# A transformer block on eight cores: value products of two steps put side by side, a fourth buffer of exponentials, rings that run on

## The chip, the cores and the metric

The kernel runs on the eight cores of one Trainium2 chip. The batch of sixteen sequences is split over them, so every core works through two sequences of 1024 rows with all the weights, and the cores don't talk to each other. The time is that of the slowest core, in microseconds (us), as a median of several executions. Engines are TensorE (PE in the rows, its weight loads PEld), VectorE (DVE), ScalarE (ACT), GpSimd (POOL) and SyncE (SP), which here only starts DMAs.

## The reference

```python
x = x + layernorm(attention(layernorm(x), W_qkv, b_qkv, W_out, b_out))
x = x + layernorm(ffn(layernorm(x), W1, b1, W2, b2))

# attention: 16 heads of 16, causal
attn = softmax(where(causal, (q @ k.T) * 0.25, -inf))
out  = (attn @ v) @ W_out + b_out
# ffn: weights rounded to -1, 0, 1
Wq = clip(round(W / (mean(abs(W)) + 1e-5)), -1, 1)
out = relu(x @ Wq1.T + b1) @ Wq2.T + b2
```

x is (16, 1024, 256) in float32, W1 (1024, 256), W2 (256, 1024).

## The kernel before

**Segments.** The program is written out as four segments, "opening", "first", "last" and "closing". Each is one list of items in an order worked out (`OPENING`, and `PLAN` for the others), and each engine runs through the list and does its share of every item. Part A of a sequence (layer norm, q, k and v) lies in the segment before its part B (attention), and part C (output product, layer norms, feed-forward) in the segment after. So "first" holds B of sequence 0 and A of sequence 1, "last" B of sequence 1 and C of sequence 0, "closing" C of sequence 1. "last" also does the first output products of its own sequence.

**Part B** has 192 slots, which the time line of the segment is counted in. Four heads form a group g (0 to 3), and 512 query rows a chunk c (0 or 1); chunk 0 has 4 steps of 128 key rows and chunk 1 has 8 (`CHUNK_STEPS`; step s is 0 to 11). Each step takes four slots, one for each head: item `st` is one bf16 score product of up to 512 columns into a bank of `ring_a` (three banks), and ScalarE writes its exponential into `probs`, of which there are `PT` = 3 buffers, each of four heads by 512. The last four steps of a chunk lie on the diagonal: they are 512, 384, 256 and 128 columns wide, and GpSimd masks their 128 diagonal columns (item `mask`, L1004). Item `pv` is the value product of a step: eight float32 instructions, four heads beside each other in four column quarters of the array, accumulated in the bank `acc` over the steps of a chunk (L1378). It stands `PV_LAG` = 2 steps behind: after the fourth score product of step p of the segment (slot 4p + 3) comes the value product of step p - 2 (L302 to L310). ScalarE or VectorE copies `acc` to `oT` (`take`), TensorE transposes it (`ot`), VectorE divides.

**What is packed into the slots.** `PLAN` gives for each further piece of work the slots in which its items stand: `s`, score products ahead of time whose row maxima VectorE reduces (L1170) from `ring_d` (banks counted by `DR`; in "opening" and "first" the bank `facc` is the fourth); `split` and `nm`, which turn the maxima into three bf16 rows that a DMA of SP lays under the queries (`stack_max`, L879); q and k products `qk`, their lower parts `ql`; v; transposes; and the feed-forward part. Queries and keys are stacked by twelve DMAs and one of factors for each group and chunk, issued one after another on SP's queue (`stack`, L809 and L801). A stack begins when the score products of two groups before are through (a wait on `a_full`), for some groups when `ql` is done, and behind the `stack_max` that stands ahead of it on SP. The item `s` of that group and chunk waits for all of it.

**Feed-forward.** For a unit u of two times 128 hidden columns: `hid` (TensorE into `ring_a`), relu into `r` (L677), `h_hi` (a copy by GpSimd in "last", L689, by ScalarE in "closing"), `h_lo` (VectorE, L699), `ffn` (TensorE into `facc`, L1508). `r`, `h_hi` and `h_lo` have `RB` = `HB` = 3 buffers: relu of unit n waits for `h_lo` of unit n - RB, the copy of `h_hi` for both `ffn` products of unit n - HB.

**Rings.** `place` gives an item its bank by its number in the segment, from 0 at each segment's start. `free` and `wait_a_free` let the first items of a segment wait until every bank of the segment before is taken.

Of the kernel before, what the change touches and what calls it, by code (L numbers as in the profile page):

```python
# [66 lines left out]

QL_LAG = 3
# [31 lines left out]
DR, AR, PT, HB, RB, RQ = {"opening": 4, "first": 4, "last": 3, "closing": 3}, 3, 3, 3, 3, 2  # L100
# [91 lines left out]
def trip(name, units, chunks):  # L192
# [105 lines left out]
    for m in range(n_slots):  # L298
        if has_b:
# [58 lines left out]
def transformer_block(nc, x, w_qkv, b_qkv, w_out, b_out, w1, b1, w2, b2, out):  # L358
# [62 lines left out]

    COUNTED = ("d", "d_take", "a_claim", "a", "a_act", "a_dve", "hi", "ql", "ln_x", "ln_c")
# [4 lines left out]
    class Segment:  # L427
# [13 lines left out]
        def step(self, g, s):  # L441

            return self.ib * NG * NS + (self.steps[g, s] if g >= 0 else g * NS + s)

# [22 lines left out]
        def place(self, what, item, buffers):  # L467

            return self.index[what][item] % buffers
# [14 lines left out]
    with ctx:  # L484
# [51 lines left out]
        oT = sb("oT", [P, CH, BANK], F32)  # L536
# [9 lines left out]
        query_factors = oT[ROW_MAX:P, 0, 0:P // 2].bitcast(BF16)  # L546
# [76 lines left out]

        def ln_count(seg, ln, d, piece):
# [304 lines left out]
        def _(pool):  # L929
# [33 lines left out]
            def work(seg):  # L963
                for item in seg.items:
# [30 lines left out]
                    elif kind == "mask":  # L995
# [3 lines left out]
                        if kt >= CT * c:  # L999
                            off = P * kt - BANK * c  # L1000
                            diag = probs[seg.step(g, s) % PT][:, :, off:off + P]
# [41 lines left out]
        def _(act):  # L1043
            def work(seg):
                for item in seg.items:
# [21 lines left out]
                    elif kind == "st":  # L1067
# [41 lines left out]
                    elif kind == "take" and (seg.name, *key) not in VECTOR_TAKES:  # L1109
# [3 lines left out]
                        nc.scalar.activation(oT[:, c, :], acc[:, :], ACT.Copy).then_inc(o_taken, 1)  # L1113
# [11 lines left out]
        def _(dve):  # L1125

            def work(seg):
                for item in seg.items:
# [138 lines left out]
                    elif kind == "take" and (seg.name, *key) in VECTOR_TAKES:  # L1267
                        g, c = key
                        dve.wait_ge(pv_step, seg.step(g, CT * (c + 1) * (c + 2) // 2 - 1) + 1)
                        nc.vector.tensor_copy(oT[:, c, :], acc[:, :]).then_inc(o_taken, 1)  # L1270
# [42 lines left out]
        def _(pe):  # L1313
            pe.wait_ge(const_pool, N_CONST)

            def rows_product(bank, i, lhs_hi, lhs_lo, cols, w_hi, w_lo, f0, lo_taken):
# [223 lines left out]
```

## Time and profile before

| what | value |
|---|---|
| median of 3 runs | 424.49 us (423.97 to 425.68) |
| profiled execution | 424.79 us |
| its span on the slowest core (core 1) | 423.2 us |
| spans of the eight cores | 417.4 to 423.2 us |
| mean granted clock of TensorE on them | 0.973 to 0.988 |
| TensorE busy | 381.6 us, 90% |
| VectorE busy | 327.7 us, 77% |
| ScalarE busy | 267.6 us, 63% |
| GpSimd busy | 178.9 us, 42% |

The span runs from the first to the last instruction of a core. All times within it count from its start. A busy share is a mean over parts with different limits, so the stretches are looked at one by one. Matmuls are pipelined: in a timeline the length of a matmul row includes the way through the array, and what TensorE really spends is read from one start to the next. "Idle before" in brackets names what ended the wait. On core 1 score products of "first" begin at 53.6 us, those of "last" at 199.8, the last one stands at 366.8, and "closing" follows.

### The profile page before, as it was taken

How to read it: one execution, taken by the hardware profiler on the slowest of the kernel's cores; microseconds unless marked ns; L12 is line 12 of the kernel's file. 1: busy time of each engine (PE TensorE's matmuls, PEld its weight loads, DVE VectorE, ACT ScalarE, POOL GpSimd, SP SyncE). 2: the span in 40 equal slices, each digit the busy share in tenths (PEclk: the TensorE clock that was granted, in tenths of full speed). 3: DMA queues.
4: the chain of work that ended last, by engine and by line, in shares of the span. 5: the costliest groups of instructions: out<-in, count | busy, mean ns of one | idle time of the engine just before them, and what ended most of it. 6: DMA issues, size and time to landing. Idle time of an engine off the chain costs nothing.

```text
span 423.2 us, 10933 instructions; the slowest of 8 cores (417.4 to 423.2 us)
## 1 busy us (share of the span) xinstructions
PE 381.6 (90%) x2943; PEld 231.2 (55%) x2943; DVE 327.7 (77%) x705; ACT 267.6 (63%) x586; POOL 178.9 (42%) x274
## 2 busy tenths in 40 slices
PE   6678789999999999999998989999999998797991
PEld 6566444444346455433574445656666652287891
DVE  2969886899999768798878888898877856466663
ACT  1534047766977686686658875855666758648761
POOL 5790215286885624302215634114543335514342
PEclk9989969999999999999999999999999999998997
DMA  6753270022121002202230131024201000100011
GB/s 171 213 119 84 59 184 15 0 77 79 29 58 54 21 8 83 67 1 81 78 102 0 28 87 41 3 78 121 61 3 50 2 3 2 51 2 0 3 51 50
DMA packets 27826, 23.49 MB, mean 56 GB/s; under 512 B 6474, under 2 KB 27402, under 8 KB 27770
## 3 DMA queue, kind: packets, MB, share of 16 engines
q1 hardware_dynamic: 27418, 22.34, 18.8%
q8 instruction: 28, 0.46, 0.5%
q0 software_dynamic: 352, 0.46, 0.5%
q14 instruction: 28, 0.23, 0.2%
HBM read 7.74 MB, written 2.10 MB: 23 GB/s over the span
## 4 chain that ended last, share of the span: by engine, by line
PE 58%; DVE 11%; SPq 9%; issue 7%; POOL 6%; DMA 4%; ACT 4%; DVEq 0%; ACTq 0%; POOLq 0%
PE acc L1378 11%; PE ring_a L1362 11%; PE ring_d L1399 10%; SPq L809 8%; PE ring_a L1493 5%; PE facc L1508 5%; PE ring_d L1322 4%; DVE pm L1170 3%; DMA qst<-factors 3%; PE ring_d L1455 3%; DVE stats L1292 2%; PE facc L1399 2%; POOL rstd L1018 2%; PE ring_d L1439 2%; DMA bqk_col<-L_attn_b_qkv 2%
## 5 line engine op out<-in xcount | busy, mean ns | idle before, releaser
L1077 ACT ACTIVATE probs<-ring_a 128x512 f32<-128x512 f32 (+3 forms) x384 | 168.9, 493 | 83.7 <-PE ring_a L1362 82.3
L1170 DVE TENSOR_REDUCE pm<-ring_d 128x1 f32<-128x512 f32 (+3 forms) x256 | 157.6, 653 | 19.5 <-PE ring_d L1399 18.2
L1362 PE MATMUL ring_a<-qst,kst 99*128 99x512 bf16 (+3 forms) x384 | 120.2, 332 | 3.2 <-ACT probs L1077 2.7
L1399 PE MATMUL ring_d<-kst,qst 128*128 128x128 bf16 (+4 forms) x491 | 93.5, 276 | 9.5 <-DMA qst<-factors 3.3
L1004 POOL TENSOR_SCALAR_AFFINE_SELECT probs<-probs 128x512 f32<-128x512 f32 x64 | 42.3, 662 | 96.3 <-ACT probs L1077 95.4
L1378 PE MATMUL acc<-probs,v 128*17 128x512 f32 (+3 forms) x768 | 80.4, 491 | 0.2
L1399 PEld LDWEIGHTS ring_d<-kst,qst 128*128 128x128 bf16 (+1 forms) x491 | 38.3, 99 | 54.1 <-issue 41.4
L1362 PEld LDWEIGHTS ring_a<-qst,kst 99*128 99x128 bf16 x384 | 36.0, 98 | 43.9 <-issue 33.4
L1170 DVE TENSOR_REDUCE pm<-facc 128x1 f32<-128x512 f32 (+3 forms) x48 | 31.5, 656 | 5.3 <-PE facc L1399 5.1
L1508 PE MATMUL facc<-w2T,h_hi 128*128 128x256 f32 x128 | 30.8, 322 | 3.5 <-DVE h_lo L699 3.0
L677 ACT ACTIVATE r<-ring_a,b_col 128x256 f32<-128x256 f32 x54 | 22.6, 469 | 17.4 <-PE ring_a L1493 16.9
L1015 POOL TENSOR_SCALAR var<-mv 128x2 f32<-128x2 f32 (+1 forms) x20 | 6.4, 321 | 59.5 <-DVE mv L1299 59.3
L699 DVE TENSOR_TENSOR h_lo<-r,h_hi 128x512 fp32r<-128x512 f32 x32 | 24.5, 765 | 5.8 <-ACT h_hi L691 5.6
L1508 PEld LDWEIGHTS facc<-w2T,h_hi 128*128 128x128 f32 x128 | 20.8, 192 | 9.2 <-issue 7.8
L1378 PEld LDWEIGHTS acc<-probs,v 128*17 128x17 f32 x768 | 13.0, 95 | 23.4 <-issue 21.7
L1508 PE MATMUL facc<-w2T,h_lo 128*128 128x256 f32 x128 | 25.5, 280 | 0.0
L1292 DVE BATCH_NORM_STATS2 stats<-y 128x6 f32<-128x256 f32 x48 | 17.9, 416 | 4.8 <-POOL y L712 3.3
L1399 PE MATMUL facc<-kst,qst 128*128 128x128 bf16 (+4 forms) x85 | 18.5, 289 | 1.6 <-DMA qst<-factors 1.0
L1018 POOL TENSOR_TENSOR rstd<-var,half_neg 128x2 f32<-128x2 f32 (+1 forms) x22 | 19.8, 900 | 0.0
L1508 PEld LDWEIGHTS facc<-w2T,h_lo 128*128 128x128 f32 x128 | 19.7, 190 | 0.0
L689 POOL CAST h_hi<-r 128x512 fp32r<-128x512 f32 x16 | 10.2, 639 | 21.4 <-ACT r L677 14.2
L1341 PE MATMUL ring_a<-ident_bf 128*128 128x128 bf16 x205 | 16.4, 241 | 2.3 <-POOL ident_bf L939 2.3
(174 smaller groups left out, 604.3 us busy)
## 6 DMA issues: line engine op xcount, KB each, us to landing
qst<-qc SPq DMA_DIRECT2D x93, 64.0 KB, 3.1
kst<-kc SPq DMA_DIRECT2D x92, 64.0 KB, 3.0
xin<-x SPq DMA_DIRECT2D x4, 512.0 KB, 5.1
xin<-x SPq DMA_DIRECT2D x2, 1024.0 KB, 6.3
out<-y SPq DMA_DIRECT2D x3, 512.0 KB, 3.4
y<-L_ffn_W SPq DMA_DIRECT2D x1, 1024.0 KB, 9.6
vst<-L_attn_W_qkv SPq DMA_DIRECT2D x6, 128.0 KB, 6.3
hat_y<-L_ffn_W SPq DMA_DIRECT2D x1, 512.0 KB, 10.4
```

Of the source, the lines that this page charges most:

```text
L677: op = nc.scalar.activation(dst, src, ACT.Relu, bias=bias)
L699: ops.tensor_tensor(h_lo[:, u % HB, :, :], r[:, u % RB, :, :], h_hi[:, u % HB, :, :].bitcast(F32), ALU.subtract).then_inc(h_lo_done, 1)
L809: eng.dma_start(dst, src[heads, term, cols]).then_inc(done, 16)
L1004: nc.gpsimd.affine_select(out=diag, in_=diag, compare_op=ALU.is_ge, fill=0.0, base=0, pattern=[[0, GROUP], [1, P]], channel_multiplier=-1) ...
L1018: nc.gpsimd.tensor_tensor(rstd[:, e, 0:t], var[:, e, 0:t], half_neg[:, 0:t], ALU.pow).then_inc(ln_sems["rstd"][k], 1)
L1077: nc.scalar.activation(probs[seg.step(g, s) % PT][:, j, off:BANK], bank[:, off:BANK], ACT.Exp, scale=SCALE).then_inc(a_taken, 1)
L1170: nc.vector.tensor_reduce(pm[:, k0 // BANK, i, js[0]:js[-1] + 1], bank[:, 0:w * len(js)].rearrange("p (j w) -> p j w", w=w), AX_X, ALU.max ...
L1292: op = nc.vector.bn_stats(stats[:, e, i, :], src[:, t0 + i, :])
L1362: nc.tensor.matmul(bank[:, off:BANK], kst[g % 2][0:ROWS, j, P * kt:P * (kt + 1)], qst[g % 2][0:ROWS, c, j, off:BANK], start=True, stop=Tru ...
L1378: mm = nc.tensor.matmul(acc[QUAD * j:QUAD * j + HD + 1, off:BANK], v[:, kt, GROUP * (g % NG) + j, 0:HD + 1], probs[seg.step(g, s) % PT][:, ...
L1399: mm = nc.tensor.matmul(bank[:, n * w + x0:n * w + x1], qst[g % 2][0:rows, i // CT, j, P * (i % CT):P * (i % CT + 1)], kst[g % 2][0:rows, ...
L1508: mm = nc.tensor.matmul(facc[:, D * t:D * (t + 1)], h[:, u % HB, i, P * t:P * (t + 1)], w2T[:, f, :], start=(f == 0 and n == 0 and t == 0) ...
```

## The change

The value products of an even step and of the odd step after it are issued together, where the odd one stood; so an even step's product moves back by four slots and an odd one's stays. There are four buffers of exponentials. The last step of each chunk (128 columns) shares the buffer of the step before it, which uses only 256 columns. The memory comes from `r`, `h_hi`, `h_lo` (two buffers instead of three) and from `oT` (one instead of one per chunk). `ring_a` and `ring_d` go on over the segment borders where both segments have the same number of banks, and an item waits for the last user of its own bank only. `PLAN` is as it was.

```diff
+SHARING_STEPS, SHARED = (CHUNK_STEPS[0] - 1, sum(CHUNK_STEPS) - 1), 128
-DR, AR, PT, HB, RB, RQ = {"opening": 4, "first": 4, "last": 3, "closing": 3}, 3, 3, 3, 3, 2
+DR, AR, PT, HB, RB, RQ = {"opening": 4, "first": 4, "last": 3, "closing": 3}, 3, 4, 2, 2, 2
                 if p >= PV_LAG:
-                    items.append(("pv", *sequence[p - PV_LAG]))
+                    items += value_products(*sequence[p - PV_LAG])
                 elif name == "last":
-                    items.append(("pv", -1, p - PV_LAG + last_steps))
+                    items += value_products(-1, p - PV_LAG + last_steps)
         elif m < PV_LAG:
-            items.append(("pv", -1, m - PV_LAG + last_steps))
+            items += value_products(-1, m - PV_LAG + last_steps)
+def value_products(g, s):
+    return [("pv", g, s - 1), ("pv", g, s)] if s % 2 else []
...
+    BUFFER_OF, STEPS_UP_TO = [], []
+    for name in ("first", "last"):
+        for _, s in unit_steps(ORDER[name]):
+            if s not in SHARING_STEPS:
+                STEPS_UP_TO.append(0)
+            BUFFER_OF.append(len(STEPS_UP_TO) - 1)
+            STEPS_UP_TO[-1] = len(BUFFER_OF)
...
         def place(self, what, item, buffers):
-            return self.index[what][item] % buffers
+            return (self.index[what][item] + self.start(what)) % buffers
+        def start(self, what):
+            banks = {"d": DR, "a_claim": dict.fromkeys(NAMES, AR)}.get(what)
+            if banks is None or self.name == NAMES[0]:
+                return 0
+            front = self.front()
+            if banks[front.name] != banks[self.name]:
+                return 0
+            return (SIZE[front.name][what] + front.start(what)) % banks[self.name]
+        def last_user(self, what, item, buffers):
+            n = self.index[what][item]
+            if n >= buffers:
+                return self, list(self.index[what])[n - buffers]
+            if self.name == NAMES[0]:
+                return None
+            front, place = self.front(), self.place(what, item, buffers)
+            banks = DR[front.name] if what == "d" else buffers
+            users = [user for user in front.index[what] if front.place(what, user, banks) == place]
+            return (front, users[-1]) if users else None
...
-        oT = sb("oT", [P, CH, BANK], F32)
+        oT = sb("oT", [P, BANK], F32)
...
+        def columns(s, first, last=BANK):
+            shift = BANK - SHARED if s in SHARING_STEPS else 0
+            return slice(first - shift, last - shift)
         def wait_a_free(eng, seg, claim):
-            n = seg.index["a_claim"][claim]
-            if n < AR:
-                need(eng, a_taken, seg.base["a_act"])
-                need(eng, a_taken_dve, seg.base["a_dve"])
-            else:
-                wait_a_taken(eng, seg, *list(seg.index["a_claim"])[n - AR])
+            last = seg.last_user("a_claim", claim, AR)
+            if last:
+                wait_a_taken(eng, last[0], *last[1])
...
-                        if j == 0:
-                            need(act, pv_step, seg.step(g, s) - PT + 1)
+                        if j == 0 and s not in SHARING_STEPS and seg.buffer(g, s) >= PT:
+                            act.wait_ge(pv_step, STEPS_UP_TO[seg.buffer(g, s) - PT])
-                        nc.scalar.activation(probs[seg.step(g, s) % PT][:, j, off:BANK], bank[:, off:BANK], ACT.Exp,
+                        nc.scalar.activation(probs[seg.buffer(g, s) % PT][:, j, columns(s, off)], bank[:, off:BANK], ACT.Exp,
...
-                        need(pe, d_taken, seg.free("d", "d_take", item, DR[seg.name]))
+                        wait_d_free(seg, item)
```

## Rows read from the trace of the kernel before

**Rows 1.** Windows: stretch, its length, busy us of each engine (x instructions), clock, DMA, GB/s.
```profile
100.00:140.00 40.00, 38.98 (x309) 19.85 (x307) 37.51 (x90) 29.25 (x68) 28.94 (x36) 1.00 0.19 54
```
**Rows 2.** Timeline of TensorE at 147 us: start us, length us, engine, line, operands.
```profile
147.15 0.38 PE L1399 MATMUL ring_d<-kst,qst 96*128 96x512 bf16 x1
147.37 0.38 PE L1362 MATMUL ring_a<-qst,kst 99*128 99x512 bf16 x1
147.68 1.05 PE L1378 MATMUL acc<-probs,v 128*17 128x512 f32 x8
148.66 0.39 PE L1399 MATMUL facc<-kst,qst 96*128 96x512 bf16 x1
```
**Rows 3.** Timeline of TensorE, 350 to 369 us: single value products and two adjacent ones.
```profile
350.83 0.63 PE L1378 MATMUL acc<-probs,v 128*17 128x256 f32 x8
351.39 0.39 PE L1362 MATMUL ring_a<-qst,kst 99*128 99x512 bf16 x1
...
352.92 0.41 PE L1378 MATMUL acc<-probs,v 128*17 128x128 f32 x8
...
368.30 0.85 PE L1378 MATMUL acc<-probs,v 128*17 128x256 f32 x16
```
**Rows 4.** Weight loads of value products: all (busy, mean ns), and those at 368 us.
```profile
L1378 PEld LDWEIGHTS acc<-probs,v 128*17 128x17 f32 x768 | 13.0, 95 | 23.4 <-issue 21.7
...
368.30 0.56 PEld L1378 LDWEIGHTS acc<-probs,v 128*17 128x17 f32 x16 [0.17 <-issue]
```
**Rows 5.** Windows, value products alone (L1378): length, PE and PEld busy us (x instructions).
```profile
85.80:107.40 21.60, 6.91 (x72) 1.19 (x72) 1.00 0.27 77
...
133.80:141.90 8.10, 2.52 (x24) 0.43 (x24) 1.00 0.20 54
...
166.70:178.60 11.90, 3.54 (x40) 0.56 (x32) 1.00 0.25 71
...
189.60:201.10 11.50, 4.88 (x40) 0.53 (x32) 1.00 0.27 76
...
221.90:249.40 27.50, 6.73 (x56) 0.93 (x56) 1.00 0.11 31
...
349.00:370.00 21.00, 8.35 (x88) 1.46 (x80) 1.00 0.08 27
```
**Rows 6.** Chain of waits at 166 to 179 us, its last DMA: start us, length us.
```profile
176.40 2.19 DMA qst<-factors
```
**Rows 7.** Waits of TensorE: us in total, times, longest.
```profile
PE ring_d L1399 <- DMA qst<-factors: 3.3, 4, 1.6
...
PE facc L1399 <- DMA qst<-factors: 1.0, 2, 0.8
```
**Rows 8.** Timelines of TensorE and VectorE at 55 us, and a window.
```profile
55.54 1.22 PE L1399 MATMUL ring_d<-kst,qst 96*128 96x256 bf16 x5 [1.53 <-DVE pm L1170]
...
56.13 1.62 DVE L1170 TENSOR_REDUCE pm<-ring_d 128x1 f32<-128x384 f32 x3 [0.73 <-PE ring_d L1399]
...
58.00:62.00 4.00, 4.00 (x15) 1.79 (x13) 3.34 (x6) 2.89 (x7) 0.64 (x1) 0.50 0.94 214
```
**Rows 9.** Timelines of TensorE and ScalarE, 357 to 361 us.
```profile
357.37 0.38 PE L1362 MATMUL ring_a<-qst,kst 99*128 99x512 bf16 x1 [0.24 <-ACT probs L1077]
...
358.66 0.82 PE L1362 MATMUL ring_a<-qst,kst 99*128 99x512 bf16 x3
359.89 0.38 PE L1362 MATMUL ring_a<-qst,kst 99*128 99x512 bf16 x1 [0.41 <-ACT probs L1077]
...
359.15 2.07 ACT L1077 ACTIVATE probs<-ring_a 128x512 f32<-128x512 f32 x4 [0.45 <-PE ring_a L1362]
```
**Rows 10.** Timelines of GpSimd, TensorE and VectorE: feed-forward units at 291 to 297 us.
```profile
291.29 0.61 POOL L689 CAST h_hi<-r 128x512 fp32r<-128x512 f32 x1 [1.53 <-ACT probs L1077]
...
293.65 0.40 PE L1508 MATMUL facc<-w2T,h_lo 128*128 128x256 f32 x2
...
296.99 1.47 DVE L699 TENSOR_TENSOR h_lo<-r,h_hi 128x512 fp32r<-128x512 f32 x1
```

More of the change, by code:

```diff
@@ L443, in step, with buffer @@
             return self.ib * NG * NS + (self.steps[g, s] if g >= 0 else g * NS + s)
+        def buffer(self, g, s):
+            return BUFFER_OF[self.step(g, s)]
         def diagonal(self, g, s):
@@ L467, in place, with front @@
         def place(self, what, item, buffers):
-            return self.index[what][item] % buffers
+            return (self.index[what][item] + self.start(what)) % buffers
[7 more added lines that the diff above has]
+            return (SIZE[front.name][what] + front.start(what)) % banks[self.name]
+        def front(self):
+            return Segment(NAMES[NAMES.index(self.name) - 1], self.ib - 1)
+        def last_user(self, what, item, buffers):
[8 more added lines that the diff above has]
+            return (front, users[-1]) if users else None
     def need(eng, semaphore, value):
@@ L545, in transformer_block @@
         key_factors = factors[ROW_MAX:P, :]
-        query_factors = oT[ROW_MAX:P, 0, 0:P // 2].bitcast(BF16)
+        query_factors = oT[ROW_MAX:P, 0:P // 2].bitcast(BF16)
         zeros = factors[0:3 * GROUP * CT, :]
@@ L1000, in work @@
                             off = P * kt - BANK * c
-                            diag = probs[seg.step(g, s) % PT][:, :, off:off + P]
+                            diag = probs[seg.buffer(g, s) % PT][:, :, columns(s, off, off + P)]
                             wait_a_taken(pool, seg, "st", g, s, GROUP - 1)
@@ L1112, in work @@
                         act.wait_ge(pv_step, seg.step(g, CT * (c + 1) * (c + 2) // 2 - 1) + 1)
-                        nc.scalar.activation(oT[:, c, :], acc[:, :], ACT.Copy).then_inc(o_taken, 1)
+                        nc.scalar.activation(oT[:, :], acc[:, :], ACT.Copy).then_inc(o_taken, 1)
                     elif kind in ("norm1", "norm") and (seg.name, *key) not in VECTOR_NORMS and not is_vector_half(seg, kind, key[0], key[2]):
@@ L1269, in work @@
                         dve.wait_ge(pv_step, seg.step(g, CT * (c + 1) * (c + 2) // 2 - 1) + 1)
-                        nc.vector.tensor_copy(oT[:, c, :], acc[:, :]).then_inc(o_taken, 1)
+                        nc.vector.tensor_copy(oT[:, :], acc[:, :]).then_inc(o_taken, 1)
                     elif kind in ("norm1", "norm") and ((seg.name, *key) in VECTOR_NORMS or is_vector_half(seg, kind, key[0], key[2])):
@@ L1314, in _, with wait_d_free @@
             pe.wait_ge(const_pool, N_CONST)
+            def wait_d_free(seg, item):
+                last = seg.last_user("d", item, DR[seg.name])
+                if last:
+                    pe.wait_ge(d_taken, last[0].done("d_take", *last[1]))
             def rows_product(bank, i, lhs_hi, lhs_lo, cols, w_hi, w_lo, f0, lo_taken):
@@ L1378, in work @@
                             mm = nc.tensor.matmul(acc[QUAD * j:QUAD * j + HD + 1, off:BANK], v[:, kt, GROUP * (g % NG) + j, 0:HD + 1],
-                                                  probs[seg.step(g, s) % PT][:, j, off:BANK], start=(kt == 0), stop=(kt == CT * (c + 1) - 1))
+                                                  probs[seg.buffer(g, s) % PT][:, j, columns(s, off)], start=(kt == 0), stop=(kt == CT * (c + 1) - 1))
                         mm.then_inc(pv_step, 1)
@@ L1413, in work @@
                         for i in range(CT):
-                            mm = nc.tensor.transpose(bank[:, i * P:(i + 1) * P], oT[:, c, i * P:(i + 1) * P], ident[:, :])
+                            mm = nc.tensor.transpose(bank[:, i * P:(i + 1) * P], oT[:, i * P:(i + 1) * P], ident[:, :])
                         mm.then_inc(d_full, 1)
```

## The prediction

> **What bounds the kernel now.** I read the page's busy times and slices first: TensorE is busy 90% of the span, and in the slices between about 62 and 349 us it stands at 9 nearly everywhere. A window of that part shows it closer: from 100 to 140 us TensorE is busy 38.98 of 40 us, VectorE 37.51, ScalarE 29.25 [rows 1]. The reader is to see two engines near full there and ScalarE with a quarter to spare. Then the timeline of TensorE around a value product. Two ordinary products of 512 columns start 0.22 us apart (147.15, 147.37). From the last one to the value product it is 0.31, so 0.09 is lost on entering; from its start to the next ordinary product it is 0.98 (147.68 to 148.66) [rows 2]. At the end of the last unit the kernel already has two value products with nothing between them: 256 columns, then 128, sixteen instructions in 0.85 us. The 128-column one alone is 0.41 long, so the second started 0.85 - 0.41 = 0.44 after the first. A 256-column one by itself holds TensorE 0.56 (350.83 to 351.39) [rows 3]. A seam thus saves the leaving (0.56 - 0.44 = 0.12) and the next entering (0.09): **0.21 us for each pair**.
>
> Last I read the chain of waits. It is not TensorE throughout: from 166.7 to 178.6 it runs through the twelve issues of a stack on SP's queue, one after another, and ends with a 2.19 us DMA for which TensorE stands [rows 6]. Chains of that kind hold 85.8 to 107.4, 133.8 to 141.9, 166.7 to 178.6 and 189.6 to 201.1; 221.9 to 249.4 is held by VectorE, ScalarE and GpSimd and then by such a chain. The chain's own length doesn't depend on TensorE.
>
> **The change part by part.** The sum is made against the profiled execution, 424.8 us (span 423.2 and 1.6 around it), which lies 0.3 above the median of 424.49.
>
> *Pairs.* 96 value products become 48 pairs; one (rows 3) is adjacent already. Of the 96, 9 + 3 + 5 + 5 + 7 = 29 lie in the five chains and 11 behind 349 us (their instructions by eight) [rows 5]. The other 56 make 28 pairs where TensorE is the limit: 28 x 0.21 = **5.9 us gained**.
>
> The Trainium skill speaks against this price: "TensorE: Matmul & The Clock Gate", Part 3, has a weight load run beside a matmul in flight only where its row group differs, and all value products use all rows. By it each seam would hold one load. The loads of the adjacent pair are sixteen in 0.56 us while its matmuls run 0.85, so here at least some were loaded beside running matmuls [rows 4], and I keep 0.21; with a load of 95 ns in each seam it would be 0.115, and the gain 3.2.
>
> *What the shift does to the chains.* The first product of a pair moves by four slots, from behind an even step (slot 3 mod 8) to behind the odd one (7 mod 8). A chain that starts in between starts sooner by that product, and TensorE does it while it would have idled at the chain's end. By the plan that is so for the maxima of (1, 0) in slot 35 of "first" (the chain from 85.8), for the copies that wait for the score product of slot 143 (166.7) and of slot 175 (189.6), and for the q and k products in slots 36 and 37 of "last" (238.8). Where the chain's end lies in those four slots the product moves behind the wait and adds itself: scores (3, 1) at slot 116 (141.9) and scores (2, 0) at slot 51 of "last", both 256 columns wide, 0.56 each. The gain can't be above the waits for these DMAs, 3.3 and 1.0 us [rows 7]; on the other side the two added products with nothing gained would cost 1.1. I take **1.8 gained**: about 1.0 and 0.8 for slots 143 and 175, 0.4 for slot 35 (VectorE's reductions stand ahead of it), 0.7 for slot 36, less 1.1.
>
> *Rings go on.* At the start of "first" TensorE waits until every reduction of the opening is taken; with the ring going on, the first score bank needs only the reduction four places back. TensorE idles 1.53 us before 55.54, VectorE 0.73 before 56.13 [rows 8]. VectorE then has work at once, so at least 0.7; no more than 1.5; **1.0 gained**. The granted clock is 0.50 from 58 to 62 us, the 1.2 GHz level, after that idle time [rows 8]. Should it stay at 2.4 GHz, VectorE's 3.34 us in that window bound it next, so no more than 0.7 there; I count none. At the other two segment borders no wait over 0.2 us stands.
>
> *The end of the score part.* Behind 349 us ScalarE and TensorE take turns: a fourth score product of a step starts at 357.37 and the next at 359.89, 2.52 us for a step, in which ScalarE idles 0.45 because TensorE is at a value product [rows 9]. With pairs TensorE is away 0.31 + 0.86 + 0.98 = 2.15 after the fourth product (0.86 is a full product without its leaving, 0.98 - 0.12), the next exponential starts 0.49 later as now (358.66 to 359.15), five exponentials of 2.07 / 4 = 0.52 follow, and the next fourth product comes 0.22 behind: 5.46 against 2 x 2.52, 0.4 lost. Two pairs are full; the third meets the short exponentials of the diagonal, where ScalarE's store is emptied sooner. **1.2 lost**; none to 2.
>
> *Two buffers of r, h_hi and h_lo.* A copy to h_hi must now wait for the second products of two units before. In "last" six of sixteen begin too soon for that, by 1.4 to 2.8 us (counted in the timeline); the worst begins at 291.29 where the products end at 294.05, and then its VectorE half would still be 2.3 us away (296.99 less 294.05 and 0.61) [rows 10]. GpSimd waits, not TensorE. Queued behind it is a diagonal mask, which TensorE wants eight slots later. relu waits in the same way for the h_lo of two units before, which stands ahead of it by the plan. **0.3 lost**, from nothing to the six delays in full, some 12.
>
> *VectorE.* From 100 to 140 us it has 2.5 us to spare [rows 1]; six pairs there give TensorE 1.3, and score products now come in denser bursts between pairs. **0.6 lost**, from nothing to the 1.3.
>
> *At nothing.* The exponential's wait for its buffer: the product that frees it stands in TensorE's queue ahead of the score product the exponential needs anyway. One oT: the transposes that read it stand ahead of the next unit's last product. The sharing of a buffer by a 256 and a 128-column step adds no instruction. Take and transposes of a unit keep their distance, as the odd product doesn't move.
>
> **Sum:** 424.8 - 5.9 - 1.8 - 1.0 + 1.2 + 0.3 + 0.6 = 418.2; against the median 0.3 less, 417.9.
>
> **The rivals.** *The freed time turns into other waits.* VectorE at 94% [rows 1] and the copies on SP's queue [rows 6] speak for it; then the pairs and the chains give nothing, and 424.5 - 1.0 + 1.2 + 0.3 = 425.0, no change. Against it: TensorE's waits for these DMAs are 4.3 us in all [rows 7]. "TensorEngine Tiling (Array Packing)", Performance Considerations, of the Trainium skill, warns likewise that emptying the banks may become the limit; no run here yet shows it. Half of this would be 421.5.
>
> *A load in the seam:* if the second product's weights came only when the first is through, 28 seams would each be longer by a load of 95 ns, 2.7 us in all: 420.6. The adjacent pair speaks against it [rows 4]. It is what the rule on row groups cited above would do here.
>
> *Slower: two buffers of h.* If the six delays of about 2 us reach TensorE, 12 us come on top: 429.9. It decides from the point where a delayed copy ends behind the place at which VectorE wants it; the worst place has 2.3 us of slack, and GpSimd's queue would have to lose that.
>
> *More:* the clock of 55 to 62 us stays up and the end costs nothing: 417.9 - 0.7 - 1.2 = 416.0, and to 413.8 with all waits of rows 7 gone.
>
> *The rings don't help* because VectorE limits that border: 418.9, within the forecast's own range of 415.5 to 420.8.
>
> **How the numbers follow.** Forecast 0.62; more 0.10; seam 0.04; half of the freed time lost 0.09; all of it lost 0.09; slower 0.06. I predict 418.0. The range from 413.8 to 422.8 leaves out the last two and little above the low end. What a measurement can tell from no change is about 0.5%, 2.1 us: faster (under 422.4) 0.84, same 0.10, slower 0.06.
>
> **What would show it.** Right: value products as 16 instructions in a row; a second full product 0.85 to 0.90 us behind the first; the wait before the first score product of "first" under 0.8 us; the DMA waits around 178 and 200 us shorter and the one around 142 longer by about a product; per full pair 0.4 us more idle ScalarE behind 349 us. Wrong: waits of TensorE for ring_a or ring_d between 62 and 349 us that grow by more than 3 us together; a load between two products of a pair; TensorE waiting longer for h_lo than it does now.

## The result, and the profile after

The changed kernel takes **434.86 us** (median, 434.21 to 436.44) where the kernel before, run beside it, takes 424.78: a ratio of 1.0242 (95% interval 1.0206 to 1.0278), 10 us slower. The forecast was 418.0, in a range that ended at 422.8. In some executions one die shows a lower granted clock and the time is longer (e2_rings: 458.66 us, with 0.82 to 0.84 on four cores), so the times given from here on are medians of the other executions.

The engines' busy times on the slowest core, and the chain of waits by engine:

```profile
PE 384.6 (89%) x2943; PEld 239.7 (55%) x2943; DVE 325.5 (75%) x705; ACT 265.3 (61%) x586; POOL 178.9 (41%) x274
...
PE 64%; DVE 10%; issue 9%; ACT 5%; POOL 4%; SPq 3%; DMA 3%; ACTq 0%; DVEq 0%; POOLq 0%
```

The busy shares say little: TensorE 89% where it was 90%. SP's queue has left the chain (3%, it was 9%). What changed is seen in the window that answers to [rows 1] (length, then PE, PEld, DVE, ACT, POOL, clock):

```profile
100.00:140.00 40.00, 37.53 (x293) 18.86 (x291) 34.09 (x80) 27.14 (x63) 27.44 (x34) 0.98 0.15 49
```

In the same 40 us TensorE issues 293 matmuls, not 309, VectorE 80 operations, not 90, ScalarE 63, not 68. All three are less busy than before. No engine became the bound; they wait more for one another.

The edit itself did what the prediction said. The timeline of TensorE and its loads around a pair, to be held against [rows 2, 3 and 4]:

```profile
153.62 0.38 PE L1419 MATMUL ring_a<-qst,kst 99*128 99x512 bf16 x1
...
153.92 0.13 PEld L1435 LDWEIGHTS acc<-probs,v 128*17 128x17 f32 x8 [0.27 <-issue]
153.93 1.91 PE L1435 MATMUL acc<-probs,v 128*17 128x512 f32 x16
154.37 0.12 PEld L1435 LDWEIGHTS acc<-probs,v 128*17 128x17 f32 x4 [0.31 <-issue]
154.80 0.12 PEld L1435 LDWEIGHTS acc<-probs,v 128*17 128x17 f32 x4 [0.31 <-issue]
155.77 0.39 PE L1456 MATMUL ring_d<-kst,qst 96*128 96x512 bf16 x1
```

Sixteen instructions in a row; from the pair's start to the next product 155.77 - 153.93 = 1.84 us, which with 0.98 for the second product [rows 2] leaves 0.86 for the first. The second product starts at about 154.80; its first four loads have run at 154.37 and its last four run at 154.80, when its predecessor still has matmuls in flight. The Trainium skill ("TensorE: Matmul & The Clock Gate", Part 3) lets a load run beside a matmul only where the row group differs; these products use all rows, and here the measurement decides: no load stands in the seam.

### The profile page after: what moved, and what is told of

Same layout as the page of the kernel before. It is cut to its first block, busy times and chain, and to the rows that moved or that the text cites. A ratio compares the mean times of both kernels' runs of the same rounds, so it can differ in the third digit from the quotient of the medians.

```text
span 433.7 us, 10915 instructions; the slowest of 8 cores (428.9 to 433.7 us)
## 1 busy us (share of the span) xinstructions
PE 384.6 (89%) x2943; PEld 239.7 (55%) x2943; DVE 325.5 (75%) x705; ACT 265.3 (61%) x586; POOL 178.9 (41%) x274
## 4 chain that ended last, share of the span: by engine, by line
PE 64%; DVE 10%; issue 9%; ACT 5%; POOL 4%; SPq 3%; DMA 3%; ACTq 0%; DVEq 0%; POOLq 0%
PE acc L1435 15%; PE ring_a L1419 12%; PE ring_d L1456 11%; PE ring_a L1550 5%; PE facc L1565 5%; DVE pm L1221 4%; PE ring_d L1379 4%; PE ring_d L1512 3%; SPq L860 3%; PE facc L1456 2%; ACT probs L1128 2%; DMA bqk_col<-L_attn_b_qkv 2%; PE ring_d L1496 2%; DVE stats L1343 1%; PE ring_d L1471 1%
## 5 line engine op out<-in xcount | busy, mean ns | idle before, releaser
L1128 ACT ACTIVATE probs<-ring_a 128x512 f32<-128x512 f32 (+3 forms) x384 | 166.5, 497 | 94.2 <-PE ring_a L1419 92.9
L1456 PE MATMUL ring_d<-kst,qst 96*128 96x512 bf16 (+4 forms) x484 | 93.5, 276 | 10.8 <-DVE rest L1281 3.4
L1435 PE MATMUL acc<-probs,v 128*17 128x512 f32 (+3 forms) x768 | 75.1, 510 | 0.1
L1456 PEld LDWEIGHTS ring_d<-kst,qst 96*128 96x128 bf16 (+1 forms) x484 | 37.3, 98 | 48.0 <-issue 36.8
L1435 PEld LDWEIGHTS acc<-probs,v 128*17 128x17 f32 x768 | 18.2, 98 | 36.7 <-issue 32.9
L740 POOL CAST h_hi<-r 128x512 fp32r<-128x512 f32 x16 | 11.4, 714 | 30.4 <-PE facc L1565 17.9
L1398 PE MATMUL ring_a<-ident_bf 128*128 128x128 bf16 x205 | 18.9, 262 | 2.3 <-POOL ident_bf L990 2.3
L1456 PE MATMUL facc<-kst,qst 96*128 96x128 bf16 (+4 forms) x92 | 18.1, 275 | 2.1 <-DVE pm L1221 0.9
```

What stands on the lines that cost most here:

```text
L1128: nc.scalar.activation(probs[seg.buffer(g, s) % PT][:, j, columns(s, off)], bank[:, off:BANK], ACT.Exp, scale=SCALE).then_inc(a_taken, 1)
L1435: mm = nc.tensor.matmul(acc[QUAD * j:QUAD * j + HD + 1, off:BANK], v[:, kt, GROUP * (g % NG) + j, 0:HD + 1], probs[seg.buffer(g, s) % PT][ ...
L1456: mm = nc.tensor.matmul(bank[:, n * w + x0:n * w + x1], qst[g % 2][0:rows, i // CT, j, P * (i % CT):P * (i % CT + 1)], kst[g % 2][0:rows, ...
```

## The experiments

Four theories are named in the expectations. **B**, burst: a pair keeps TensorE away 1.9 us, ScalarE and VectorE run their three or four banks dry behind it. **S**, shift: the even product, now four slots later, delays a chain. **H**: the two buffers of r, h_hi and h_lo. **C**, cover, formed on the way: where the even product stood, TensorE would have had to wait for a bank anyway; the product lay in that wait and was partly free. Moved, the wait comes first and the product behind it. "Stretches" below are those of eight score products, from the start of one to the start of the eighth after it, each time the median of the eight cores of the profiled run, read from the trace. "First" and "last" are the two segments of 192 slots.

**1. Which part costs.** The changed kernel with its value products single again (`value_products` returns `[("pv", g, s)]`), the pairing of the narrow steps alone, and the even product moved without standing adjacent.

e1_single:

```diff
-    return [("pv", g, s - 1), ("pv", g, s)] if s % 2 else []
+    return [("pv", g, s)]
```

e4_narrow:

```diff
-    return [("pv", g, s - 1), ("pv", g, s)] if s % 2 else []
+    return [] if s + 1 in SHARING_STEPS else [("pv", g, s - 1), ("pv", g, s)] if s in SHARING_STEPS else [("pv", g, s)]
...
-DR, AR, PT, HB, RB, RQ = {"opening": 4, "first": 4, "last": 3, "closing": 3}, 3, 4, 2, 2, 2
+DR, AR, PT, HB, RB, RQ = {"opening": 4, "first": 4, "last": 3, "closing": 3}, 3, 3, 3, 3, 2
```

e6_apart (the even product goes behind slot 1 of the odd step, the odd one stays behind slot 3):

```diff
+            if j == 1 and s % 2 and p >= PV_LAG:
+                items.append(("pv", sequence[p - PV_LAG][0], sequence[p - PV_LAG][1] - 1))
...
-                    items += value_products(*sequence[p - PV_LAG])
+                    items += value_products(*sequence[p - PV_LAG])[1:]
```

> The changed kernel with the value products one by one again, each where it stood before the change; four buffers of exponentials, two of each feed-forward part and the running rings stay. Theory B (burst: two products side by side keep TensorE for 1.9 us from the score banks, and three or four banks don't hold ScalarE and VectorE that long, so both run dry and then TensorE waits for them): 421.5 to 424, below the kernel before by what the running rings give at 54 us (1 to 3 us). Rival S (shift: not the burst but the move of the even product by four slots costs): the same here. Rival H (two buffers of r, h_hi and h_lo cost): 428 to 433, since they stay.

> The changed kernel with the two products of a pair two slots apart: the even one behind the second score product of the odd step, the odd one where it is. The even one is thus still shifted, by two slots instead of four, but nothing is adjacent, and the seams that the change saved are back (some 9 us of TensorE). Theory B: 422 to 427, since the 18 us of ring waits that came with the change go and the 9 come back. Rival S: 433 to 444, since half to all of the shift stays and the seams come back. Rival H: 436 to 444.

> Pairs only where both products are narrow (256 and 128 columns, the last two of a chunk: 16 pairs that hold TensorE 0.8 us together, less than one full product alone); all others one by one; three buffers of everything; running rings. Theory B: 417.5 to 421, the rings' gain and 16 x 0.2 = 3.2 us of seams with no burst. Rival S: 423 to 427, since a third of the moved products is still moved. Rival H: as B.

Measured: e1_single 425.72 (ratio to before 1.0026, 0.9994 to 1.0058), e6_apart 434.25 (1.0224, 1.0196 to 1.0252), e4_narrow 427.91 (1.0063, 1.0044 to 1.0083). The pairs cost all of it: 2.42% less 0.26%, about 9 us. Buffers and rings together are near nothing, which speaks against H; e7_three, the changed kernel with three buffers of r, h_hi and h_lo, gave no time, as they don't fit beside four buffers of exponentials (`h_lo` needs 6144 bytes of a partition, 3968 are left). e6_apart differs from e1_single only in the place of the even products, two slots later, and costs about 8 us, in the range of S: the loss needs no adjacency. e4_narrow lies above all its expectations; against e2_rings (below), from which it differs only in its 16 narrow pairs, it is 0.8% slower.

**2. Where it is lost.** The waits of the changed kernel and of e1_single, each on its slowest core (engine, what it waited for, us in total, times, longest), first the changed kernel:

```profile
ACT probs L1128 <- PE ring_a L1419: 92.9, 83, 16.6
...
DVE pm L1221 <- PE ring_d L1456: 32.3, 37, 3.3
...
PE ring_a L1419 <- ACT probs L1128: 4.0, 11, 0.6
...
PE ring_d L1456 <- DVE rest L1281: 3.4, 4, 1.8
PE ring_d L1456 <- DVE pm L1221: 3.3, 9, 1.3
...
PE ring_d L1456 <- DMA qst<-factors: 1.2, 1, 1.2
...
PE facc L1456 <- DMA qst<-factors: 0.4, 1, 0.4
```

and e1_single:

```profile
ACT probs L1128 <- PE ring_a L1419: 84.1, 89, 18.4
...
DVE pm L1221 <- PE ring_d L1456: 22.1, 36, 2.1
...
PE ring_a L1419 <- ACT probs L1128: 2.3, 7, 0.4
...
PE ring_d L1456 <- DVE pm L1221: 1.3, 4, 0.8
PE ring_d L1456 <- DVE rest L1281: 1.3, 2, 1.1
```

TensorE waits more for ScalarE and VectorE, and they wait more for TensorE. Each of the rows is small; the loss is spread. By stretches, the changed kernel loses 0.3 us or more against e1_single in 21 of 48, 13.1 us together, and gains in others; up to the last stretch the sum is 9.8. The clock is a small part of that: up to the last score product a core stands at the lower level for 5.9 us in the changed kernel and for 0.7 in e1_single (means of the eight cores, worked out from their granted clocks), and half of the difference, 2.6 us, is the most it can cost; e6_apart, with 2.4 us at the lower level, loses 10.0 us over the same stretches. The largest (2.5 us, slots 24 to 31 of "last") shows how. TensorE, ScalarE and VectorE in e1_single:

```profile
221.86 0.38 PE L1419 MATMUL ring_a<-qst,kst 99*128 99x512 bf16 x1
222.17 1.05 PE L1435 MATMUL acc<-probs,v 128*17 128x512 f32 x8
223.15 0.73 PE L1512 MATMUL ring_d<-xT_hi,wqkv_hi 128*128 128x512 f32 x2
...
226.76 0.38 PE L1456 MATMUL ring_d<-kst,qst 96*128 96x512 bf16 x1 [1.08 <-DVE rest L1281]
...
222.39 2.07 ACT L824 ACTIVATE y<-y,shift,rstd 128x256 f32<-128x256 f32 x4
...
224.90 0.69 ACT L1152 ACTIVATE qc<-ring_d,bqk_col 128x512 bf16<-128x512 f32 x1
...
225.88 0.74 DVE L1281 SCALAR_TENSOR_TENSOR rest<-ring_d,bqk_col,qc 128x512 f32<-128x512 f32 x1
```

and in the changed kernel:

```profile
226.43 0.38 PE L1419 MATMUL ring_a<-qst,kst 99*128 99x512 bf16 x1
226.87 0.70 PE L1512 MATMUL ring_d<-xT_hi,wqkv_hi 128*128 128x512 f32 x2
...
231.33 0.38 PE L1456 MATMUL ring_d<-kst,qst 96*128 96x512 bf16 x1 [1.83 <-DVE rest L1281]
...
233.76 2.50 PE L1435 MATMUL acc<-probs,v 128*17 128x512 f32 x16
...
226.96 2.07 ACT L824 ACTIVATE y<-y,shift,rstd 128x256 f32<-128x256 f32 x4
...
229.41 0.67 ACT L1152 ACTIVATE qc<-ring_d,bqk_col 128x512 bf16<-128x512 f32 x1
...
230.44 0.74 DVE L1281 SCALAR_TENSOR_TENSOR rest<-ring_d,bqk_col,qc 128x512 f32<-128x512 f32 x1
```

Count from the score product in the first row of each. ScalarE's normalisation comes 0.53 us after it in both kernels, the copy to qc 3.04 and 2.98, VectorE's remainder 4.02 and 4.01, the next product of TensorE that needs the bank 4.90 and 4.90. The value product (222.17 to 223.15) has been taken out of that time, and the time stayed: the chain of ScalarE's queue, copy and remainder sets it. The product costs nothing there. In the changed kernel it is paid later, at 233.76, and after the longer wait at the lower clock: 2.50 us for the pair. In e6_apart, where the even product stands two slots later and so ahead of the wait, this stretch is as long as in e1_single (11.70 and 11.68 us).

**3. Ahead of the pair or behind it.** The changed kernel without the first product of 32 pairs.

```diff
-    return [("pv", g, s - 1), ("pv", g, s)] if s % 2 else []
+    if s % 2 == 0:
+        return []
+    return [("pv", g, s - 1), ("pv", g, s)] if s - 1 in (0, CHUNK_STEPS[0]) else [("pv", g, s)]
...
-                        mm.then_inc(pv_step, 1)
+                        mm.then_inc(pv_step, 1 if s in (0, 1, CHUNK_STEPS[0], CHUNK_STEPS[0] + 1) else 2)
```

> The changed kernel without the first product of 32 of its 48 pairs (all but those with the first keys of a unit): this work is left out, nothing takes its place. Singly those 32 hold TensorE 0.98 us (512 columns, 16 of them) or 0.56 (256 columns, 16), 24.6 in all; in a pair 0.87 and 0.44, 21.0 in all. So the kernel prices each one where it stood before and where it stands now. Theory C (cover): ahead of a pair TensorE has waited already, so there the product is paid in full, about 21 us and 413 to 416 us here; where it stood before it lay in a wait, and e1_single is longer than this kernel in these stretches by only 12 to 17. Theory B (what a pair starves behind it is the loss): the pair costs more than its length, 25 us or more and 406 to 410 us here, while singly the products are paid in full, 22 to 25.

In 20 of the 32 stretches the removal is clean (the others hold a change of clock, or a wait that moved):

```
first products removed     in the pair (changed - e17)      singly (e1_single - e17)
11 of 512 columns          9.43, each 0.84 to 0.87           5.44, each 0.14 to 0.87
 9 of 256 columns          3.86, each 0.40 to 0.44           2.97, each 0.05 to 0.73
```

In a pair the first product costs its length (0.87, 0.44), no more: nothing is lost behind it that the second would not lose by itself. The 20 are the stretches in which the pair's price comes out as the length, so the left column alone proves little; but in the other 12 no product costs over 0.1 us more than its length. With e6_apart, B falls as the price of adjacency. Singly a 512-column product, 0.98 long, cost 0.49 on average: about half of it lay in a wait. The two columns differ by 4.9 us, about half of the 9; the other half is not priced in this way, as these products stay in e17_drop (the largest stretch is one) or their stretches can't be read. One of these stretches (slots 136 to 143 of "first"), in e1_single, the changed kernel and e17_drop:

```profile
164.34 0.27 PE L1419 MATMUL ring_a<-qst,kst 99*128 99x256 bf16 x1
164.55 1.05 PE L1435 MATMUL acc<-probs,v 128*17 128x512 f32 x8
165.53 0.39 PE L1456 MATMUL ring_d<-kst,qst 96*128 96x384 bf16 x2
165.76 0.22 PE L1419 MATMUL ring_a<-qst,kst 99*128 99x128 bf16 x1
...
166.61 0.22 PE L1419 MATMUL ring_a<-qst,kst 99*128 99x128 bf16 x1
```
```profile
166.71 0.27 PE L1419 MATMUL ring_a<-qst,kst 99*128 99x256 bf16 x1
166.83 0.38 PE L1456 MATMUL ring_d<-kst,qst 96*128 96x384 bf16 x2
167.41 0.22 PE L1419 MATMUL ring_a<-qst,kst 99*128 99x128 bf16 x1 [0.20 <-ACT probs L1128]
...
168.62 0.38 PE L1456 MATMUL facc<-kst,qst 96*128 96x384 bf16 x2 [0.16 <-DVE pm L1221]
168.84 0.22 PE L1419 MATMUL ring_a<-qst,kst 99*128 99x128 bf16 x1
168.99 1.70 PE L1435 MATMUL acc<-probs,v 128*17 128x512 f32 x16
```
```profile
164.66 0.27 PE L1421 MATMUL ring_a<-qst,kst 99*128 99x256 bf16 x1
164.77 0.38 PE L1458 MATMUL ring_d<-kst,qst 96*128 96x384 bf16 x2
165.35 0.22 PE L1421 MATMUL ring_a<-qst,kst 99*128 99x128 bf16 x1 [0.20 <-ACT probs L1130]
...
166.56 0.38 PE L1458 MATMUL facc<-kst,qst 96*128 96x384 bf16 x2 [0.16 <-DVE pm L1223]
166.78 0.22 PE L1421 MATMUL ring_a<-qst,kst 99*128 99x128 bf16 x1
```

From the last 256-column score product to the last 128-column one: 2.27 us with the value product between them (166.61 - 164.34), 2.13 without it (168.84 - 166.71), and 2.12 with it left out altogether. 0.98 us of TensorE's work cost 0.14 there, since without it TensorE waits for banks of both rings, for 0.20 and 0.16 in the rows.

The whole of e17_drop is 430.62 (1.0124, 1.0087 to 1.016), far above the 413 to 416 that C gave: 21 us of work removed, 4 us won. TensorE now waits for stacks, 7.9 us in the row below where it was 1.2:

```profile
PE ring_d L1458 <- DMA qst<-factors: 7.9, 6, 3.3
```

The stretches from slot 56 of "first" and from 48 and 104 of "last" hold these waits, 0.7 to 3.3 us on every core, and are 1.5 to 2.8 us longer than in the changed kernel; on some of the cores the clock falls there as well (last section). So the freed time went into the chains on SP's queue and into clock.

**4. Shorter work on ScalarE and VectorE.**

```diff
-                        nc.scalar.activation(probs[seg.buffer(g, s) % PT][:, j, columns(s, off)], bank[:, off:BANK], ACT.Exp,
+                        end = (off + BANK) // 2 if seg.buffer(g, s) >= 8 else BANK
+                        nc.scalar.activation(probs[seg.buffer(g, s) % PT][:, j, columns(s, off, end)], bank[:, off:end], ACT.Exp,
...
-                                                bank[:, 0:w * len(js)].rearrange("p (j w) -> p j w", w=w), AX_X, ALU.max)
+                                                bank[:, 0:w * len(js)].rearrange("p (j w) -> p j w", w=w)[:, :, 0:w // 2], AX_X, ALU.max)
```

> This kernel and r_pair leave work out: from the ninth buffer on an exponential covers only half of its columns, and every reduction of scores only half of its columns, so that ScalarE and VectorE are no longer near their limit, while TensorE's work is unchanged. Here the value products stand singly, as in e1_single. It is the yardstick for r_pair: under both theories 395 to 415 us, TensorE's waits for ring_a and ring_d small.

> The changed kernel with the same work left out as in r_single. Theory B (the burst: in the 1.9 us of a pair ScalarE and VectorE run their few banks dry, and being near full they never make it up): with consumers that have time to spare the loss is gone, and the pairs give what their seams save, 4 to 9 us less than r_single. Theory S (the even product's move by four slots delays a chain): that is not cured by shorter exponentials and reductions, so r_pair stays 3 us or more above r_single. Theory H (two buffers of h): in both kernels alike, so it says nothing of their difference.

Measured: 423.95 single, where 395 to 415 were expected, and 422.65 paired (ratios to before 0.9943 and 0.9915, with 0.9905 to 0.9981 and 0.9888 to 0.9942: not told apart). The 9 us between the two are gone, but no gain of 4 to 9 us came in their place. In the 21 stretches that lost 13.1 us the paired kernel now loses 5.5. Those where the exponentials' time stood in the way are cured (from slot 136 of "first": +0.72 becomes -0.01, from slot 40: +0.39 becomes -0.16); some of those with a copy and a remainder, which were not shortened, are not (slot 88 of "first": +0.86 and +0.69, slot 8 of "last": +0.82 and +0.94). The largest stretch, slots 24 to 31 of "last", has such a chain and yet falls from 2.49 to 0.35: TensorE's wait there is 1.26 us in place of 1.83 and the clock stays at 1.00. This was designed for B against S; it fits C, in which a wait is as long as the chain before it, but it does not exclude a part of B.

**5. Moving products the other way, or evenly.**

e9_early, on the kernel before with rings that go on (the odd product is drawn to the even one):

```diff
+    full = range(CHUNK_STEPS[0], 2 * CHUNK_STEPS[0])
+    if s in full:
+        return [("pv", g, s), ("pv", g, s + 1)] if s % 2 == 0 else []
     return [("pv", g, s)]
```

e11_shift, on e1_single (the items `take` and `ot` of each accumulator two slots later too, one of them one slot):

```diff
-PV_LAG = 2
+PV_LAG = 3
...
-            if j == GROUP - 1:
-                items.append(("mask", g, s))
+            if j == 1:
                 if p >= PV_LAG:
                     items += value_products(*sequence[p - PV_LAG])
...
+            if j == GROUP - 1:
+                items.append(("mask", g, s))
```

> The 32 products that are 512 columns wide behind no diagonal (16 pairs of the 48) are paired by drawing the odd one four slots earlier, not the even one later; all others stand singly; three buffers of everything, rings go on. Theory B: a burst is a burst, early or late; 16 of the 32 wide pairs of the changed kernel give a third to a half of its loss: 428 to 431 us. Theory S: no product comes later, so nothing is delayed and 16 seams are saved: 420 to 424 us.

> The changed kernel's buffers and rings, but value products singly, each four slots from the next, all of them two slots later than before (the copies and transposes of the accumulator two slots later too). In e6_apart the even products were two slots later as well, but stood two slots ahead of the odd ones, and the time was 434.2. Theory B: even spacing, no burst: 425 to 428 us. Theory S: the shift itself costs, as in e6_apart: 431 to 436 us.

Measured: e9_early 430.98 (1.0108, 1.0075 to 1.0141), e11_shift 449.74 (1.0549, 1.0515 to 1.0582). The first lies in B's range and by itself speaks for B; neither theory of the time forecast the second. Moved earlier, products cost too, and all moved by two slots with their spacing kept they cost some 23 us over e1_single. So neither the burst nor the delay of the even product alone is what decides; other places than the old one cost, in both directions. That lost cover is the reason in each of their stretches was not shown, and in e11_shift the accumulators' items moved as well.

**6. Can the plan follow?** Eleven items (the expectation counts ten) were moved, most of them to stand right ahead of a pair, so that it covers their chains; and the same plan with single products.

```diff
-        ("qk", 0): (120, 125, 129, 133),
+        ("qk", 0): (118, 125, 126, 134),
...
-        ("xT", 0): (79, 89),
+        ("xT", 0): (79, 86),
...
-        ("xT", 1): (98, 98),
+        ("xT", 1): (102, 102),
...
-        ("acc", 1, 1): (4, 8),
+        ("acc", 1, 1): (4, 14),
...
-        ("attention_out", -1, 0): (11, 13, 18, 18, 19, 26, 24, 26, 29),
+        ("attention_out", -1, 0): (14, 14, 18, 18, 19, 26, 24, 26, 29),
...
-        ("qk", 1): (27, 33, 36, 37),
+        ("qk", 1): (22, 30, 36, 37),
```

> The changed kernel, with ten items of the plan moved to stand right ahead of a pair (query and key products of slots 120, 129 and 133 of "first" and 27 and 33 of "last", two transposes of X and the ones of an attention output, one accumulator's transposes). Theory C (cover: behind each of these stands a short chain, a ScalarE copy and then a VectorE remainder, that holds a bank; an even value product used to hide it and now comes behind the wait): the stretches of eight score products from slots 88, 104, 120 and 128 of "first" and 8, 24 and 32 of "last", which lose 6.5 us together between e1_single and the changed kernel, lose less than half of that, and the time is 428 to 432 us. Theory B alone (a pair starves ScalarE and VectorE, wherever the rest stands): the waits move but stay, 433 us or more.

> The plan of e14_replan with single value products: the control. Theory C: here the moved chains lose the even product that covered them, so it is slower than e1_single (426.4) by 2 to 6 us. Theory B alone: near e1_single, 425.5 to 427.5 us. If it is faster than e1_single, the moves are good by themselves and a gain of e14_replan says nothing.

Measured: e14_replan 441.85 (1.0377, 1.0321 to 1.0432), e16_replan_single 434.13 (1.02, 1.0157 to 1.0244). The control lost 8 us, more than the 2 to 6 that C gave, and the repair failed: e14_replan lies where B alone had put it. Of the seven stretches only those from slot 128 of "first" (0.73 lost against e1_single, now 0.05) and from slot 32 of "last" (0.55 lost, now 0.56 gained) lose less than half, and not because the pair is covered now: against the control it still costs 0.74 and 0.69 there, and the control itself is 0.69 and 1.24 shorter than e1_single, as an item has left each of these stretches. Elsewhere the new plan is longer in both kernels (from slot 104 of "first" 2.4 and 2.2 us). In this plan, too, the pairs cost nearly 8 us (441.85 less 434.13). Whether a plan exists in which all of them pay stays open.

**7. Pairs only where they don't lose.** `PAIRED` names the stretches; elsewhere single products. And the rings alone, on the kernel before.

```diff
+PAIRED = {'first': (3, 8, 9, 18, 20), 'last': (0, 8, 9, 12, 14, 15, 16)}
...
+                paired = p // 2 in PAIRED[name]
...
+    if not paired:
+        return [("pv", g, s)]
     return [("pv", g, s - 1), ("pv", g, s)] if s % 2 else []
```

> Pairs only in twelve stretches of eight slots, those in which the changed kernel was not slower than e1_single: five in "first" (from slots 24, 64, 72, 144, 160), seven in "last" (0, 64, 72, 96, 112, 120, 128); all other products stand singly, the rest is the changed kernel. Theory C, by which a pair's effect is local and set by what stands in its four slots: the stretches repeat their gains, 2.8 us together, 422.5 to 424.5 us. Theory B alone: every pair costs, so slower than e1_single, 427 us or more.

> The kernel before with rings that go on and one oT, but three buffers of everything and single products. All theories: it is e1_single less the price of two buffers of h. The first 48 score products of "first" take about 36.2 us in place of 37.2 (the rings), the stretch of slots 40 to 96 of "last" 53.8 as before; 423.5 to 425 us.

Measured: e15_hybrid 424.03 (0.9962, 0.9943 to 0.9982) and e2_rings 424.60 (0.9984, 0.9959 to 1.001). In e15_hybrid most single stretches are those of e1_single to 0.03 us (two, from slot 112 of "first" and 48 of "last", are 0.48 and 0.40 shorter with no pair near; in e1_single their length differs from core to core by 1.0 and 2.2 us), and the paired ones repeat the changed kernel (from slot 24 of "first" -0.23, from 72, 96 and 128 of "last" -0.32, -0.31, -0.24). That from slot 64 of "first" repeats a loss (+0.30). Two that had gained with their neighbours paired lost alone (slots 160 of "first" and 0 of "last": -0.53 and -0.40 became +0.33 each). One gain (from 96) is given back in the next stretch (+0.41). So most of a pair's effect lies within a stretch or two, and where the old place was little cover it is a gain of 0.2 to 0.35. e15_hybrid beats both kernels, by 0.4% over the one before; against the rings alone the intervals overlap, so a gain of the pairs in the whole time is not shown.

## Why the prediction was wrong, point by point

**Pairs, 28 x 0.21 = 5.9 gained: the step that failed.** The seam was right (0.86 for the first product), the price of the move was not in the sum. "The other 56 make 28 pairs where TensorE is the limit" took a busy share of 97% [rows 1] as if every product there were paid in full. A product is worth what the time shortens when it is gone, and that was 0.49 of 0.98 us. Moving it behind the wait costs the hidden half, 0.37 net for each of the 11 (0.86 less 0.49), where the seam was to give 0.21. The pairs lost about 9 us in place of the 5.9 gained. Where e17_drop prices them, lost cover makes up 4.9 of that; for the rest it is argued from rows like those above.

**Chain shift, 1.8 gained: much of it came, and was outweighed.** The waits for these DMAs fell from 4.3 [rows 7] to 1.6 (the last two rows of the changed kernel's waits). The scores at slots 72 and 160 of "first" and at the start of "last", which TensorE waits for on most cores of e1_single (0.3, 0.4 to 0.8 and 0.4 to 0.7 us), hold no wait over 0.15 us on any core of the changed kernel, and the three stretches are 0.55, 0.53 and 0.40 shorter. In e15_hybrid, where the products whose move starts two of these chains sooner (slots 143 and 175) stand singly, those two gains are gone. The product that was to add itself at slot 116 did not: the wait there is 0.2 to 0.4 us, where it was 0.4 to 0.9. But the sentence that carried the answer to the pairs was there too: "where the chain's end lies in those four slots the product moves behind the wait and adds itself". It was applied to the two DMA chains of that kind and priced at 1.1, not to the many short chains of copy, remainder and reduction, each of which has an end within some slot.

**Rings, 1.0 gained: right in size, as far as it can be told.** e2_rings is 0.7 us below the kernel before (from 1.7 below to 0.4 above); in its trace the first 48 score products take 36.1 us in place of 37.3. The wait of 1.53 us [rows 8] became two short ones in the changed kernel, and the clock of 58 to 62 us, 0.50 before, which the prediction counted at nothing, is 1.00:

```profile
53.73 0.33 PE L1456 MATMUL ring_d<-kst,qst 96*128 96x256 bf16 x2 [0.16 <-DVE pm L1221]
...
54.93 0.33 PE L1456 MATMUL facc<-kst,qst 96*128 96x256 bf16 x2 [0.27 <-DVE pm L1221]
...
58.00:62.00 4.00, 3.87 (x21) 2.04 (x20) 3.71 (x8) 2.79 (x9) 1.27 (x2) 1.00 1.08 247
```

The first eight score products take 5.50 us in e2_rings, as in the changed kernel, where it was 7.17; the eight behind them give 0.65 of it back.

**The end of the score part, 1.2 lost.** The starving is there: ScalarE stood 0.45 before a step's exponentials [rows 9] and now 1.54 once in two steps, 0.64 more where 0.4 was forecast.

```profile
359.18 3.05 ACT L1128 ACTIVATE probs<-ring_a 128x512 f32<-128x512 f32 x6 [1.54 <-PE ring_a L1419]
```

The three stretches from slots 160, 168 and 176 of "last" lose 0.30, 0.22 and 0.37 against e1_single, and 0.53 comes back behind them: 0.4 in place of 1.2, inside its bounds.

**Two buffers of r and h, 0.3 lost.** e1_single against e2_rings: 0.75 and 0.14 in two stretches of "last" (from 64 and 88), 0.9 us; the ratios to before, 1.0026 and 0.9984, say 1.8. The fourth buffer of exponentials is in that difference as well. Too small, inside the bounds. The slower rival, which made this the danger, named the wrong mechanism.

**VectorE, 0.6 lost, "from nothing to the 1.3".** The bound failed. It took the gain of TensorE as the most that could be lost; the moved products' cover, which VectorE's and ScalarE's chains had given, was larger than the gain.

**The signs to look for** were well chosen: waits for ring_a and ring_d that grow by more than 3 us would show the forecast wrong. From e1_single to the changed kernel the three rows for exponentials, reductions and remainders grow from 4.9 to 10.7; between 62 and 349 us, as the sign was put, from 3.0 in the kernel before to 7.8. Most signs of being right came true all the same (sixteen instructions in a row, the second product 0.87 behind the first, the DMA waits around 178 and 200 us gone), as they speak of the steps that held. One sum is off by 0.3 without weight: 416.0 with all waits of rows 7 gone is 413.5, not 413.8. The rival of waits (425.0) let the freed time turn into waits and stop at no change. "TensorEngine Tiling (Array Packing)", Performance Considerations, of the Trainium skill, warns that emptying the banks may be the limit; the waits here agree, but as the length of a round trip through ScalarE and VectorE, whose busy time did not grow.

## What to carry to other kernels

In a software pipeline of three queues with small rings, ask of each item not how long it is but what ends if it is taken out: read from the timeline what the next wait behind it waits for, and count that chain from an item ahead of both. If the chain does not run through the item, the item is free there, and moving it puts it on the path. An experiment that leaves items out prices each of them in both places at once, but only where nothing else moves: with 32 left out at a time, 12 could not be read.

## What was not expected of the hardware

With less work TensorE stood more, and got less clock. The span and mean granted clock of one core, in e17_drop and in the changed kernel:

```profile
core 1: 424.8 us, clock 0.940
```
```profile
core 1: 431.2 us, clock 0.984
```

The eight cores have 0.940 to 0.963 there and 0.968 to 0.984 here. As an estimate from these means, in which a microsecond at the lower of the two levels counts half, a core stands at the lower level for 40 us in e17_drop and for 20 in the changed kernel. That can cost 10 us at most, of the 17 that were left out and did not show; the waits for stacks are another part. The same in small, in the changed kernel, behind the wait of 1.83 us before 231.33 (columns as in the window above):

```profile
231.00:236.00 5.00, 4.67 (x24) 1.75 (x24) 2.75 (x6) 2.74 (x6) 4.33 (x4) 0.66 0.00 0
```

The mean of 0.66 mixes the levels of 1.2 and 2.4 GHz; it makes the pair there 2.50 us long where the one at 153.93 is 1.91. All eight cores have this drop, for 3.4 us each, and at most half of that, 1.7 us, of the 2.5 us of that stretch is due to it: the wait itself is only 0.75 longer than in e1_single (1.83 and 1.08).
